# A planner's room at hand-overs: one figure for the whole program, or one for each half chunk of scans

## The chip, the cores and the metric

The kernel runs on one core of one Trainium2 chip. The metric is the time of the program on the device in microseconds, as the median of several runs. All compute engines of the core take part (TensorE, VectorE, ScalarE, GpSimd), and SyncE issues every DMA. Each engine carries out its instructions in the order in which they are written; between engines, semaphores say when an instruction may go on.

## The reference

The reference is one layer of a model: a feed-forward part, a selective-scan part, and the feed-forward part again, each added to what comes in. The input is 4 sequences of 1024 positions with 512 features, in fp32. The feed-forward weights hold only -1, 0 and 1, with a scale for each column. Cut to what matters:

```
x = x + 0.5 * ffn(layernorm(x))
x = x + attn(layernorm(x))
x = x + 0.5 * ffn(layernorm(x))

ffn(x):  hdn = silu((x @ gate_w.T) * gate_s) * ((x @ up_w.T) * up_s)      # 512 -> 1408
         return (hdn @ down_w.T) * down_s                                 # 1408 -> 512
attn(x): h, gate = split(x @ W_in.T)                                      # 1024 channels each
         h = silu(causal_conv(h, 4 taps) + conv_b)
         ts, Bm, Cm = split(h @ Wx.T); each with an rms norm              # 128, 16, 16
         delta = softplus(ts @ Wdt.T + dt_bias)
         s[t] = exp(delta[t] * A) * s[t-1] + delta[t] * Bm[t] * h[t]      # 16 states a channel
         y[t] = sum over states of s[t] * Cm[t]  + D * h[t]
         return (y * silu(gate)) @ Wout.T
```

## The kernel before

The 4096 positions are worked off in 8 chunks of 512 (`TC`); two chunks make one sequence. For each chunk there are these stages: `ffn1` (first feed-forward part), `prep_in` (input projection, convolution, gate, the small projection), `dt0` to `dt3` (softplus for two blocks of 128 channels each), the scan, `post` (gating and output projection) and `ffn2` (second feed-forward part). `main` (line 1096 on) lists the stages in an order in which `post` and `ffn2` run three chunks behind `ffn1`; the results wait in DRAM in between. Set-up finds that the feed-forward weights need no low part, and the program then takes the branch with fewer matmuls; the other branch is planned in the same way and doesn't run. The weights come from DRAM through a ring of three slots (`wring`).

The scan of a chunk has 32 units, one for each group of 512 channels and each of the 16 states. In each unit GpSimd makes two products (L1981, into one of three buffers `sbuf`), ScalarE four exponentials (L1604, into two banks `pa`), VectorE four scans (L1781), TensorE sixteen transposes (L1451, into two banks `pt`), and then the states are weighted and summed: on VectorE (L1792), or, for four of the sixteen states, on ScalarE (L1626) with the sum on GpSimd (L1994). A chunk thus has 128 scans and a half chunk 64; the program has 1024 scans.

On each engine several threads of instructions are merged into one order: `m` (the matrix stages), `c` (convolution), `l` (norms), `d` (softplus), `s` (products, exponentials, scans), `t` (transposes and weighted sums), `z` (set-up). Each thread is in order by itself. The merging is done by `Plan.order` on the host, before the program is built: it keeps a planned clock for each engine, looks at the head of every thread of every engine, works out from the planned times of the semaphores when that head could start, and places the earliest. Ties are broken by the ranks in `FIRST`. A hand-over from another engine or a DMA counts as done at its planned end, plus a latency of the engine that signals (`LATE`), plus the room left there: `SPARE` for five threads, none for SyncE and `z`, and `MARGIN` for all others. Transposes have 0.4, the threads `s` and `t` of ScalarE and GpSimd have 0; so `MARGIN` holds for the matrix stages on all engines, the norms, the convolution and the softplus on ScalarE, VectorE and GpSimd, and the scans and sums on VectorE. The lines:

```
FIRST = {
    "pe": dict(l=0, t=0, m=1),
    "act": dict(l=0, z=1, m=1, c=1, t=3, s=4, d=5),
    "dve": dict(l=0, z=1, m=1, c=1, d=2, t=3, s=4),
    "pool": dict(l=0, m=1, c=1, d=2, t=3, s=4),
    "sp": {},
}
SPARE = {("pe", "t"): 0.4, ("act", "t"): 0.0, ("pool", "t"): 0.0, ("act", "s"): 0.0, ("pool", "s"): 0.0}
MARGIN = 0.12
LATE = {"pe": 0.2, "act": 0.12, "dve": 0.14, "pool": 0.17}
```

The order of SyncE's DMAs comes from the same plan. Nothing of the planned times reaches the chip: only the order does.

Other lines that are spoken of: the subtractions on GpSimd that make the low part of an activation for the matmuls (L1855, L1897), the gate and up matmuls of a feed-forward block (L1370) and the matmuls of the down and output projections (L1382).

Of the kernel before, what the change touches and what calls it, by code (L numbers as in the profile page):

```python
# [70 lines left out]
    "sp": {},  # L71
}
SPARE = {("pe", "t"): 0.4, ("act", "t"): 0.0, ("pool", "t"): 0.0, ("act", "s"): 0.0, ("pool", "s"): 0.0}
MARGIN = 0.12
DWELL = 12.0

WINDOW, BUSY, FULL, HALF_RATE = 3.4133, 3060, 2270.0, 1200.0
# [5 lines left out]
class Unit:  # L83


    def __init__(self, kind, c=None):
        self.kind = kind
        self.c = c
# [117 lines left out]
class Plan:  # L206
# [3 lines left out]
    def __init__(self):  # L210
        self.reach, self.now, self.clock, self.owner = {}, {}, {}, {}
        self.columns = Columns()
        self.table, self.switched, self.dma = None, 0.0, 0.0

    def order(self, threads):
        heads, out = {}, {eng: [] for eng in threads}
        for eng, those in threads.items():
            rank = FIRST[eng]
            heads[eng] = []
            for name in sorted(those, key=lambda x: rank.get(x, 9)):  # L220
                s = Sketch(eng)
                heads[eng].append((name, rank.get(name, 9), s, those[name](s, s)))
            heads[eng] = [h for h in heads[eng] if self.ahead(h)]
        while any(heads.values()):
            best = None
            for eng, those in heads.items():
                free = self.clock.get(eng, 0.0)
                for h in those:
                    name, rank, s, _ = h
                    spare = 0.0 if eng == "sp" or name == "z" else SPARE.get((eng, name), MARGIN)  # L230
                    at = free
                    for sem, value in s.events:
                        r = self.reach.get((sem, value)) if self.now.get(sem, 0) >= value else None
                        if r is None:
                            break
                        at = max(at, r + (0.0 if self.owner[sem] == eng else spare))
                    else:
                        cost = at
                        if eng == "act" and s.table and self.table and s.table != self.table:
                            cost = max(cost, self.switched + (DWELL if s.table == "ln" and name != "l" else 0.0))  # L240
                        cost += 0.01 * rank
                        if best is None or cost < best[0]:
                            best = cost, at, eng, h
            assert best is not None, "the threads wait for each other"
            _, at, eng, h = best
            name, _, s, _ = h
            out[eng].append(name)
            if eng == "sp":
                self.clock[eng] = at + ISSUE
                self.dma = max(self.dma, at + ISSUE) + s.time  # L250
                end = max(self.dma, at) + LAND
            else:
                if eng == "act" and s.table:
                    if self.table and s.table != self.table:
                        at += 1.3
                        self.switched = at
                    self.table = s.table
                end = self.columns.run(at, s.columns) if eng == "pe" else at + s.time
                self.clock[eng] = end
                end += LATE[eng]  # L260
            if s.up is not None:
                sem, by = s.up
                n = self.now.get(sem, 0)
                self.now[sem] = n + by
                self.owner[sem] = None if eng == "sp" else eng
                self.reach[sem, n + by] = max(end, self.reach.get((sem, n), 0.0))
            if not self.ahead(h):
                heads[eng].remove(h)
        return out
# [2071 lines left out]
```

## Time and profile before

| | |
|---|---|
| time, median of 3 runs | 2781.99 us (2776.15 to 2784.97) |
| time of the profiled execution | 2791.47 us |
| its span | 2789.7 us |
| busy: TensorE matmul / weight load | 2386.6 us (86%) / 1961.3 us (70%) |
| busy: VectorE | 2459.0 us (88%) |
| busy: ScalarE | 1757.2 us (63%) |
| busy: GpSimd | 2276.0 us (82%) |
| mean granted TensorE clock | 0.912 |
| DMA | 606.66 MB, mean 217 GB/s |

In the profile PE is the matmul side of TensorE and PEld its weight loads, DVE is VectorE, ACT is ScalarE, POOL is GpSimd and SP is SyncE. A group such as `sbuf<-pa,carry,sbuf` names the tile written and the tiles read. Busy shares are means over the whole span; rows for stretches of it stand further down. A wait is idle time of an engine, put down to what ended it.

### The profile page before, as it was taken

How to read it: one execution, taken by the hardware profiler on the slowest of the kernel's cores; microseconds unless marked ns; L12 is line 12 of the kernel's file. 1: busy time of each engine (PE TensorE's matmuls, PEld its weight loads, DVE VectorE, ACT ScalarE, POOL GpSimd, SP SyncE). 2: the span in 40 equal slices, each digit the busy share in tenths (PEclk: the TensorE clock that was granted, in tenths of full speed). 3: DMA queues.
4: the chain of work that ended last, by engine and by line, in shares of the span. 5: the costliest groups of instructions: out<-in, count | busy, mean ns of one | idle time of the engine just before them, and what ended most of it. 6: DMA issues, size and time to landing. Idle time of an engine off the chain costs nothing. (4 is left out here: it accounts for less than half of the span.)

```text
span 2789.7 us, 38180 instructions
## 1 busy us (share of the span) xinstructions
PE 2386.6 (86%) x12266; PEld 1961.3 (70%) x12266; DVE 2459.0 (88%) x3117; ACT 1757.2 (63%) x2995; POOL 2276.0 (82%) x1385
## 2 busy tenths in 40 slices
PE   7788888788688998899888998899888985699968
PEld 6666676676567876687767886687677763577747
DVE  6669996897899998999979999999999889999972
ACT  5475677676667575776547666676567766465531
POOL 2278679789978999799968999799988999888842
PEclk9899998899789999999999998999998985699979
DMA  8655735848585477846786487846786585366624
GB/s 295 239 201 171 268 126 177 307 125 277 182 270 190 155 261 264 322 146 216 260 291 206 150 282 251 310 148 203 271 283 200 195 280 185 110 215 210 230 92 134
DMA packets 293968, 606.66 MB, mean 217 GB/s; under 512 B 23040, under 2 KB 23808, under 8 KB 293760
## 3 DMA queue, kind: packets, MB, share of 16 engines
q1 hardware_dynamic: 293760, 604.13, 64.2%
q8 instruction: 101, 1.65, 0.2%
q14 instruction: 107, 0.88, 0.1%
HBM read 451.47 MB, written 152.57 MB: 217 GB/s over the span
## 5 line engine op out<-in xcount | busy, mean ns | idle before, releaser
L1981 POOL TENSOR_TENSOR sbuf<-dus,bring 128x1024 f32<-128x1024 f32 x512 | 1219.2, 2397 | 165.9 <-PE pt L1451 101.0
L1604 ACT ACTIVATE pa<-dls,cst 128x512 f32<-128x512 f32 x1024 | 700.2, 691 | 502.5 <-DVE sbuf L1781 494.4
L1451 PE MATMUL pt<-ident,sbuf 128*128 128x128 f32 x4096 | 665.1, 300 | 178.8 <-DVE sbuf L1781 59.8
L1451 PEld LDWEIGHTS pt<-ident,sbuf 128*128 128x128 f32 x4096 | 538.9, 155 | 311.3 <-DVE sbuf L1781 92.7
L1370 PE MATMUL pm<-xT,wring 128*128 128x512 f32 x2816 | 709.2, 400 | 14.3 <-DVE xT L1662 5.3
L1781 DVE TENSOR_TENSOR_SCAN sbuf<-pa,carry,sbuf 128x512 f32<-128x512 f32 x512 | 636.2, 1269 | 19.3 <-ACT pa L1604 10.2
L1781 DVE TENSOR_TENSOR_SCAN sbuf<-pa,sbuf 128x512 f32<-128x512 f32 x512 | 606.7, 1207 | 39.1 <-ACT pa L1604 23.3
L1382 PE MATMUL pm<-wring,act 128*128 128x512 f32 x2176 | 590.0, 414 | 27.6 <-DVE hd L1709 7.9
L1792 DVE SCALAR_TENSOR_TENSOR acc<-pt,cT,acc 128x512 f32<-128x512 f32 x768 | 547.9, 737 | 72.5 <-PE pt L1451 69.2
L1370 PEld LDWEIGHTS pm<-xT,wring 128*128 128x128 f32 x2816 | 518.8, 190 | 116.6 <-issue 13.0
L1382 PEld LDWEIGHTS pm<-wring,act 128*128 128x128 f32 x2176 | 406.0, 195 | 117.9 <-issue 14.2
L1393 PE MATMUL pm<-xT,wring 128*128 128x512 f32 x1512 | 412.8, 422 | 69.7 <-DMA wring<-wsp 29.8
L1855 POOL TENSOR_TENSOR act<-hd,act 128x512 fp32r<-128x512 f32 x240 | 312.0, 1306 | 102.8 <-ACT act L1484 102.0
L1393 PEld LDWEIGHTS pm<-xT,wring 128*128 128x128 f32 x1512 | 293.6, 202 | 137.8 <-DMA wring<-wsp 37.0
L1994 POOL TENSOR_TENSOR acc<-acc,tmp 128x512 f32<-128x512 f32 x192 | 248.1, 1292 | 40.2 <-ACT tmp L1626 39.7
L1480 ACT ACTIVATE th<-pm,csh 128x512 f32<-128x512 f32 x176 | 120.8, 686 | 110.5 <-PE pm L1370 109.4
L1484 ACT ACTIVATE act<-hd 128x512 fp32r<-128x512 f32 x240 | 148.9, 624 | 60.9 <-DVE hd L1709 54.6
L1626 ACT ACTIVATE tmp<-pt,cT 128x512 f32<-128x512 f32 x192 | 131.4, 684 | 75.2 <-POOL acc L1994 61.3
L1667 DVE SCALAR_TENSOR_TENSOR aa<-th,pm 128x512 f32<-128x512 f32 x176 | 117.7, 669 | 43.6 <-ACT th L1480 43.3
L1671 DVE SCALAR_TENSOR_TENSOR hd<-aa,csh,pm 128x512 f32<-128x512 f32 x176 | 129.0, 733 | 16.7 <-PE pm L1370 14.6
L1897 POOL TENSOR_TENSOR act<-hd,act 128x512 fp32r<-128x512 f32 x64 | 82.2, 1287 | 64.6 <-ACT act L1545 64.5
L1407 PE MATMUL pm<-wxs,act 128*128 128x224 f32 x672 | 99.5, 299 | 17.7 <-DVE hd L1731 17.7
(142 smaller groups left out, 2269.4 us busy)
## 6 DMA issues: line engine op xcount, KB each, us to landing
wring<-wsp SPq DMA_DIRECT2D x408, 512.0 KB, 4.4
bring<-b_d SPq DMA_DIRECT2D x256, 256.0 KB, 3.9
xn_d<-tb SPq DMA_DIRECT2D x24, 1024.0 KB, 9.8
xnb<-xn_d SPq DMA_DIRECT2D x19, 1024.0 KB, 7.2
x_d<-tb SPq DMA_DIRECT2D x16, 1024.0 KB, 6.3
u_d<-hd SPq DMA_DIRECT2D x64, 256.0 KB, 6.3
sg_d<-hd SPq DMA_DIRECT2D x64, 256.0 KB, 4.7
tb<-x_d SPq DMA_DIRECT2D x16, 1024.0 KB, 7.0
```

Source lines behind the costliest of these rows:

```text
L1370: ins = e.matmul(pm[b][:, :], wring[:, slot, up if light else pw, k * P:(k + 1) * P], xT[:, px, k, :], start=(pw, px, k) == (0, 0, 0), sto ...
L1382: ins = e.matmul(pm[u.bank[tt]][:, :], act[:, px, u.k, tt * P:(tt + 1) * P], wring[:, u.slot, pw + u.half, :], start=u.first and (pw, px) ...
L1393: ins = e.matmul(pm[u.bank][:, :], wring[:, u.slot, pw, k * P:(k + 1) * P], xT[:, px, k, :], start=(pw, px, k) == (0, 0, 0), stop=end)
L1451: ins = e.matmul(pt[u.pt[tt]][:, k * P:(k + 1) * P], sbuf[:, u.s3, k, tt * P:(tt + 1) * P], ident[:, :], is_transpose=True, start=True, st ...
L1484: e.activation(act[:, 0, u.k, :], hd[:, u.h, :], ACT.Copy).then_inc(S.a_hi, 1)
L1604: e.activation(pa[k % 2][:, :], dls[:, k, :], ACT.Exp, scale=col(C_A + (4 * u.ig + k) * N + u.n)).then_inc(S.a_exp, 1)
L1626: e.activation(dst, pt[u.pt[tt]][:, :], ACT.Copy, scale=cT[:, u.c % 4, tt, u.n:u.n + 1]).then_inc(S.a_cmul, 1)
L1781: e.tensor_tensor_scan(d, pa[k % 2][:, :], d, init, ALU.mult, ALU.add).then_inc(S.v_scan, 1)
L1792: e.scalar_tensor_tensor(acc[:, tt, :], pt[u.pt[tt]][:, :], cT[:, u.c % 4, tt, u.n:u.n + 1], acc[:, tt, :], ALU.mult, ALU.add).then_inc(S. ...
L1855: e.tensor_tensor(act[:, 1, u.k, :], hd[:, u.h, :], act[:, 0, u.k, :], ALU.subtract).then_inc(S.g_lo, 1)
L1981: e.tensor_tensor(sbuf[:, u.s3, h * m:(h + 1) * m, :], dus[:, h * m:(h + 1) * m, :], bring[:, u.s2:u.s2 + 1, :].broadcast_to([P, m, TC]), ...
L1994: e.tensor_tensor(acc[:, tt, :], acc[:, tt, :], tmp[:, :], ALU.add).then_inc(S.g_cadd, 1)
```

## The change

`MARGIN` becomes a list of 17 figures. While the program is planned, the planner counts the scans that it has placed on VectorE: place 0 of the list holds until the first one is placed, place 1 for scans 1 to 64 (the first half of chunk 0), place 2 for the second half of chunk 0, and so on; place 16 holds for the last 64 scans and what comes after them. Set-up is planned by the same planner and uses place 0. Places 0, 2, 3, 4, 6, 7 and 9 keep the old figure; places 1, 10 and 11 become 0.3, 12 and 13 become 0.4, 8 and 16 become 0.18, 5 and 14 become 0, and 15 becomes 0.09. `SPARE`, `FIRST` and `LATE` stay as they are. The diff:

```diff
--- before.py
+++ after.py
@@ -71,7 +71,8 @@
     "sp": {},
 }
 SPARE = {("pe", "t"): 0.4, ("act", "t"): 0.0, ("pool", "t"): 0.0, ("act", "s"): 0.0, ("pool", "s"): 0.0}
-MARGIN = 0.12
+
+MARGIN = (0.12, 0.3, 0.12, 0.12, 0.12, 0.0, 0.12, 0.12, 0.18, 0.12, 0.3, 0.3, 0.4, 0.4, 0.0, 0.09, 0.18)
 DWELL = 12.0
 
 WINDOW, BUSY, FULL, HALF_RATE = 3.4133, 3060, 2270.0, 1200.0
@@ -210,7 +211,7 @@
     def __init__(self):
         self.reach, self.now, self.clock, self.owner = {}, {}, {}, {}
         self.columns = Columns()
-        self.table, self.switched, self.dma = None, 0.0, 0.0
+        self.table, self.switched, self.dma, self.scans = None, 0.0, 0.0, 0
 
     def order(self, threads):
         heads, out = {}, {eng: [] for eng in threads}
@@ -222,12 +223,12 @@
                 heads[eng].append((name, rank.get(name, 9), s, those[name](s, s)))
             heads[eng] = [h for h in heads[eng] if self.ahead(h)]
         while any(heads.values()):
-            best = None
+            best, margin = None, MARGIN[min((self.scans + 63) // 64, 16)]
             for eng, those in heads.items():
                 free = self.clock.get(eng, 0.0)
                 for h in those:
                     name, rank, s, _ = h
-                    spare = 0.0 if eng == "sp" or name == "z" else SPARE.get((eng, name), MARGIN)
+                    spare = 0.0 if eng == "sp" or name == "z" else SPARE.get((eng, name), margin)
                     at = free
                     for sem, value in s.events:
                         r = self.reach.get((sem, value)) if self.now.get(sem, 0) >= value else None
@@ -245,6 +246,7 @@
             _, at, eng, h = best
             name, _, s, _ = h
             out[eng].append(name)
+            self.scans += (eng, name) == ("dve", "s")
             if eng == "sp":
                 self.clock[eng] = at + ISSUE
                 self.dma = max(self.dma, at + ISSUE) + s.time
```

## Rows read from the trace of the kernel before

**Rows 1.** Busy time by stretches, cut at every 64th scan: start:end, length, engines.
```profile
core 0: us, PE busy (x) PEld busy (x) DVE busy (x) ACT busy (x) POOL busy (x), PEclk, DMA share, GB/s
0.00:179.60 179.60, 136.42 (x602) 113.57 (x603) 101.18 (x199) 95.54 (x174) 58.87 (x67) 0.91 0.73 260
179.60:340.90 161.30, 137.68 (x697) 112.47 (x697) 154.47 (x191) 107.11 (x187) 131.90 (x76) 0.92 0.61 205
340.90:521.90 181.00, 156.72 (x804) 130.27 (x803) 151.05 (x197) 135.04 (x236) 157.73 (x96) 0.89 0.56 185
521.90:691.70 169.80, 143.68 (x789) 118.88 (x788) 151.44 (x190) 107.29 (x186) 143.52 (x92) 0.95 0.64 218
691.70:844.00 152.30, 117.07 (x531) 92.03 (x530) 140.64 (x172) 101.25 (x163) 129.50 (x78) 0.80 0.70 234
844.00:983.70 139.70, 129.60 (x746) 109.92 (x745) 136.95 (x166) 90.68 (x186) 125.01 (x75) 0.98 0.54 178
983.70:1157.30 173.60, 151.99 (x772) 122.62 (x771) 158.03 (x213) 113.72 (x181) 150.02 (x92) 0.96 0.79 279
1157.30:1303.90 146.60, 136.20 (x783) 114.27 (x782) 142.91 (x171) 103.40 (x181) 134.46 (x85) 1.00 0.58 191
1303.90:1497.40 193.50, 169.34 (x828) 136.43 (x826) 169.14 (x220) 124.72 (x200) 158.37 (x96) 0.93 0.78 264
1497.40:1643.40 146.00, 139.98 (x792) 118.60 (x793) 139.27 (x169) 105.09 (x196) 138.89 (x82) 0.98 0.59 187
1643.40:1815.00 171.60, 148.82 (x748) 121.48 (x746) 158.41 (x217) 110.13 (x177) 147.10 (x92) 0.91 0.83 288
1815.00:1958.40 143.40, 137.63 (x775) 115.97 (x775) 139.62 (x163) 101.62 (x179) 136.47 (x83) 0.99 0.54 176
1958.40:2123.90 165.50, 142.40 (x731) 115.57 (x729) 156.42 (x197) 107.13 (x173) 144.04 (x86) 0.94 0.79 271
2123.90:2285.70 161.80, 141.97 (x768) 118.25 (x769) 141.14 (x170) 111.14 (x203) 147.43 (x87) 0.91 0.63 213
2285.70:2404.40 118.70, 68.74 (x299) 52.66 (x296) 110.90 (x128) 70.78 (x115) 111.98 (x59) 0.60 0.51 180
2404.40:2553.20 148.80, 134.14 (x696) 108.92 (x697) 142.64 (x172) 84.82 (x131) 126.27 (x70) 0.91 0.57 183
2553.20:2681.90 128.70, 108.19 (x560) 89.27 (x558) 125.02 (x142) 66.75 (x104) 110.97 (x64) 0.88 0.59 195
2681.90:2789.70 107.80, 86.04 (x370) 70.11 (x368) 39.82 (x60) 20.93 (x34) 23.50 (x21) 0.88 0.40 126
```

**Rows 2.** Waits of VectorE from first to last scan: total us, times, longest.
```profile
DVE acc L1792 <- PE pt L1451: 68.2, 54, 8.4
DVE sbuf L1781 <- ACT pa L1604: 33.5, 51, 3.5
DVE sbuf L1781 <- POOL sbuf L1981: 22.3, 18, 4.3
```

**Rows 3.** Timeline in half chunk 8: start us, us, instruction, idle before and releaser.
```profile
1404.88 2.40 POOL L1918 TENSOR_TENSOR spw<-spx,spw 128x1024 f32<-128x1024 f32 x1 [2.55 <-DMA spw<-u_d]
...
1408.63 0.69 ACT L1626 ACTIVATE tmp<-pt,cT 128x512 f32<-128x512 f32 x1 [4.29 <-POOL acc L1994]
...
1410.22 0.75 DVE L1792 SCALAR_TENSOR_TENSOR acc<-pt,cT,acc 128x512 f32<-128x512 f32 x1 [7.22 <-PE pt L1451]
```

**Rows 4.** Timeline of TensorE around the last scan's end.
```profile
2653.31 1.18 PE L1382 MATMUL pm<-wring,act 128*128 128x512 f32 x4
...
2718.34 42.59 PE L1370 MATMUL pm<-xT,wring 128*128 128x512 f32 x176 [2.66 <-DVE xT L1662]
```

**Rows 5.** Timeline in half chunk 13: a hand-over from TensorE to VectorE.
```profile
2220.81 0.63 PE L1451 MATMUL pt<-ident,sbuf 128*128 128x128 f32 x4
...
2221.48 0.75 DVE L1792 SCALAR_TENSOR_TENSOR acc<-pt,cT,acc 128x512 f32<-128x512 f32 x1 [1.66 <-PE pt L1451]
```

**Rows 6.** Waits of GpSimd's products, whole span: total us, times, longest.
```profile
POOL sbuf L1981 <- PE pt L1451: 101.0, 50, 8.6
```

## The prediction, made before the changed kernel ran

> **What bounds the kernel now.** I read the page first: TensorE, VectorE and GpSimd are all busy for 82 to 88% of the span, so no average names the limit. Then I read the busy time by stretches, cut at every 64th scan [rows 1]. The first row is all that comes before the first scan, the next sixteen are the half chunks of scans, the last is what follows the last scan. What to see there: VectorE's column against the length of each row. In the half chunks 1, 5, 7, 9, 11, 12, 15 and 16 VectorE is busy for 94.5 to 98%, and in no half chunk for less than 83%. Length less busy time is VectorE's idle time: 6.8, 30.0, 18.4, 11.7, 2.8, 15.6, 3.7, 24.4, 6.7, 13.2, 3.8, 9.1, 20.7, 7.8, 6.2 and 3.7 us for half chunks 1 to 16, 184 us in all. So the span can be written as one sum: 179.6 us up to the first scan, 2318 us of VectorE's work between the first and the last scan, 184 us in which it idles there, and 107.8 us behind the last scan, 2789.7 together. TensorE has up to 0.96 of a half chunk in the rows 9 and 11, so it runs close beside VectorE there; but its idle time is larger than VectorE's in the other stretches apart from 2, 8, 9 and 13.
>
> Next I read what ends VectorE's idle time between the first and the last scan [rows 2]: 68.2 us are waits of the accumulation (L1792) for transposes of the scanned states on TensorE, 33.5 us waits of the scans (L1781) for the exponentials of ScalarE, 22.3 us for the products of GpSimd. These are few and long: the 54 waits for transposes have a mean of 1.3 us and a longest of 8.4 us. One of them, in half chunk 8, shows how they arise [rows 3]: GpSimd sat 2.55 us at the head of its queue for a DMA, the sum of the states stood behind that, ScalarE's next copy waited for the sum, the transposes for the copy's bank, and VectorE stood still for 7.22 us although other work existed. The written order was not wrong about what was needed; it was wrong about when things would be there.
>
> What stands behind the last scan is of another kind. TensorE ended the matmuls that can be done ahead at 2654.5 us, 27 us before the last scan ends at 2681.9, and the last feed-forward block runs there as 42.59 us of matmuls without interruption [rows 4]. It follows the last scan whatever order was chosen before it.
>
> **The change part by part.** *The instructions.* No instruction, wait, buffer, DMA or tile is added or removed; the order is worked out before the program runs. That term is 0, with no range, because nothing of it runs on the chip.
>
> *Set-up and opening.* Place 0 of the new figures is 0.12 as before, and it holds until the planner has placed the first scan. So the 179.6 us ahead of the first scan keep their order, term 0. The 107.8 us behind the last scan are placed with 0.18 in place of 0.12, but there is one chain left and nothing to choose from: term 0.
>
> *What a larger figure does.* The planner adds the figure to the planned time at which an instruction may follow one of another engine or a DMA. On the chip the hand-over itself is much shorter: transposes that end at 2221.44 us release VectorE at 2221.48 [rows 5], 0.04 us, where the plan has 0.2 and the figure on top. So the figure isn't needed for the hand-over; it is room against drift between the plan and the chip. With 0.3 or 0.4 an instruction whose input has been there for longer is taken first, and VectorE gets its transposes and exponentials with more in hand; the price is that the plan believes chains to be slower than they are. The waits that can go are those of [rows 2]; those in the rows 3 manner, with a DMA that is microseconds late, are not covered by 0.3 us of room, but they are dealt anew when the order around them changes. In the same move SP's queue is dealt anew, for its order comes out of the same plan.
>
> *Half chunks with more room* (1, 8, 10, 11, 12, 13 and 16: 0.3, 0.18, 0.3, 0.3, 0.4, 0.4, 0.18). They hold 81.7 of the 184 us. What can they come to? The nearest rows are the other half chunks of the same kind at 0.12: the first halves (1, 3, ... 15) have a median idle time of 6.5 us, the second halves (2, 4, ... 16) of 12.4 us. Half chunks 8 and 13, at 24.4 and 20.7, stand far above: brought to their medians they give 12.0 and 14.2 us. Half chunk 10 gives 0.8. Those that stand under their median may be dealt a worse order: 11 loses 2.7 and 12 loses 3.3; 1 is at the median, and 16, which has only the last scans to place, I leave alone. Sum: 21 us gained. Bounds: if all seven came down to the best of their kind (2.8 and 3.7) they would give 59 us; if all came up to the worst of their kind (20.7 and 30.0) they would lose 100 us.
>
> *Half chunks with less room* (5, 14 and 15: 0, 0 and 0.09). They idle for 16.8 us now. With no room VectorE meets more short waits; I take each to its median, 3.7 and 4.6 us lost at 5 and 14, nothing at 15: 8 us lost. Bounds: 8 us gained at the best of their kind, 55 us lost at the worst.
>
> *Half chunks with the old figure* (2, 3, 4, 6, 7 and 9). The first pick that differs lies in half chunk 1, and each plan goes on from the last one's state, so these are dealt anew too. Half chunks 2, 3 and 6 stand 17.6, 11.9 and 3.2 us above their medians, 7 stands 2.8 below, 4 and 9 are within 1 us. Nothing in the change aims at them, so I take half of the balance of 30 us: 15 us gained. Bounds: 67 us gained, 66 us lost, by the best and worst of their kind.
>
> *Sum.* 21 + 15 - 8 = 28 us of idle time less. Not all of it reaches the end, for where VectorE idles less TensorE and GpSimd come next: in half chunks 9 and 11 TensorE is at 0.96 and GpSimd at 0.95 already [rows 1]. I take seven tenths, 20 us. The profiled execution took 2791.47 us, which becomes 2771.5; it stands 9.5 us above the median of the runs, 2781.99, so the time to be measured is 2762 us, 0.7% faster.
>
> **The rivals.** *Nothing that can be measured.* The figures move by 0.06 to 0.28 us where the waits of [rows 2] have means of 0.7 to 1.3 us, and eight half chunks are full to 95%. If the waits go from one place to another without a balance, the time is 2782 us, between 2774 and 2790. This takes in that the order hardly changes at all, which I can't exclude from a profile.
>
> *Slower: products get ahead of the subtractions on GpSimd.* GpSimd's products (L1981) have a figure of their own, zero, and keep it, while its subtractions for the next matmuls (L1855, L1897) get 0.3 or 0.4 in half chunks 1 and 10 to 13. Against those the products look earlier than before and are put ahead. On the chip GpSimd works in the written order, and a product waits at the head of its queue until TensorE has emptied one of the three buffers: 101.0 us in 50 waits, longest 8.6 [rows 6], about three to a half chunk with a mean of 2.0 us. Should these double in the five half chunks, GpSimd stands still for 15 x 2.0 = 30 us more, with the subtractions queued behind it, the matmuls waiting for those, and the transposes waiting behind the matmuls. If two thirds of that reach VectorE with none of the gain, the time is 2802 us. It decides from the point where it outweighs the 20 us above: for it speaks that GpSimd is busy for 91 to 95% of half chunks 11 and 13; against it that in 1, 10 and 12 it has 21 to 29 us idle.
>
> *Slower at the end:* work of TensorE that is planned too late piles up behind the last scan. It has 50 us of idle time in half chunk 14 and ends 27 us ahead [rows 1, 4], so only what goes beyond 27 us is paid there. I count it with the rival before.
>
> *Slower by the clock.* In half chunk 14 TensorE is busy for 68.74 of 118.7 us and the granted clock is 0.60, near the lower of its two levels, 1.2 GHz of 2.4; one matmul takes 68.74 / 299 = 230 ns there, against 141.97 / 768 = 185 ns in half chunk 13 at 0.91 [rows 1], with somewhat different kinds in the two. If the larger room spreads TensorE's work in one of the half chunks 10 to 13 thinner, so that its clock falls likewise, its matmuls need up to 1.25 times 142, or 177 us, 16 us more than half chunk 13 is long now; the time would be 2798 us without the gain. Against it: in half chunk 14, at that clock, VectorE idled for 7.8 us only, for there was little TensorE work. The Trainium skill ("TensorE: Matmul & The Clock Gate", Part 1: The HAM clock gate) says that the slow clock is the default state and that activity releases it; rows 7 and 14 of the half chunks (clock 1.00 and 0.60) agree with it. By that rule the gain is lost wherever the new order leaves TensorE longer gaps; by the rows it is lost only where TensorE also holds VectorE up.
>
> **How the numbers follow.** About 0.3%, 8 us, is what a measurement of this kernel can tell from no change. Forecast, faster: 0.52, with a range of its own from 2722 to 2773 (its far end is the 60 us by which the sum grows if the half chunks with the old figure give the whole 30 and those with more room half of their 59, all of it reaching the end). Nothing measurable: 0.22. Slower: 0.26, of which 0.20 for the products with what piles up at the end, around 2802, and 0.06 for the clock, 2798. The range leaves out the worse half of the slower cases, some 0.13, and a little at the low end: 2722 to 2800.
>
> **What would show it.** Right: the idle time of VectorE between the first and the last scan falls from 184 to about 160 us, most of it in half chunks 8, 13, 2 and 3, and the waits of L1792 for transposes fall from 68 to about 50 us, while the stretches before the first and behind the last scan keep 179.6 and 107.8 us within 2 us. Wrong: GpSimd's waits for transposes rise over 130 us (the products' rival), or half chunks 5 and 14 idle for over 20 us together, or the stretch behind the last scan is longer.

## The result, and the profile after

| | before | changed |
|---|---|---|
| time, median | 2785.11 us (10 runs) | 2769.09 us (10 runs) |
| range of the runs | 2776.15 to 2801.91 | 2763.39 to 2784.03 |
| ratio to before | | 0.9948, 95% interval 0.9929 to 0.9967 |
| profiled execution | 2791.47 us | 2764.55 us |
| its span | 2789.7 us | 2762.7 us |
| VectorE busy | 2459.0 us | 2458.1 us |
| mean granted TensorE clock | 0.912 | 0.918 |

The change makes the kernel 0.5% faster. The two profiled executions lie 27 us apart, the medians 16 us: the one of before is 6.4 us over its median, the changed one 4.5 us under its own. So single half chunks below are read with that scatter in mind.

The busy time by stretches of the changed kernel, cut as in [rows 1] at every 64th scan (start:end, length, then each engine's busy time):

```profile
core 0: us, PE busy (x) PEld busy (x) DVE busy (x) ACT busy (x) POOL busy (x), PEclk, DMA share, GB/s
0.00:179.80 179.80, 136.58 (x603) 113.39 (x604) 101.26 (x200) 95.62 (x174) 58.87 (x67) 0.90 0.73 259
179.80:338.90 159.10, 134.27 (x687) 108.72 (x686) 153.67 (x188) 106.53 (x183) 131.62 (x75) 0.95 0.63 206
338.90:517.70 178.80, 155.14 (x829) 129.41 (x829) 153.67 (x201) 135.69 (x242) 159.17 (x96) 0.93 0.57 189
517.70:685.90 168.20, 146.17 (x778) 119.22 (x777) 151.34 (x190) 108.48 (x187) 145.06 (x93) 0.94 0.66 226
685.90:845.80 159.90, 123.94 (x584) 97.95 (x583) 146.93 (x182) 109.52 (x180) 133.76 (x80) 0.86 0.67 236
845.80:980.80 135.00, 126.11 (x726) 107.46 (x725) 132.33 (x160) 88.41 (x177) 119.96 (x72) 0.96 0.53 175
980.80:1155.00 174.20, 156.78 (x792) 126.46 (x791) 161.25 (x222) 116.05 (x184) 153.31 (x94) 0.95 0.83 282
1155.00:1303.40 148.40, 139.70 (x790) 117.43 (x789) 141.47 (x167) 103.36 (x181) 139.47 (x87) 0.99 0.56 184
1303.40:1484.30 180.90, 152.91 (x757) 124.20 (x756) 165.78 (x215) 115.53 (x189) 148.25 (x92) 0.89 0.83 279
1484.30:1627.40 143.10, 138.29 (x793) 116.98 (x792) 136.06 (x163) 103.57 (x194) 136.94 (x80) 0.99 0.55 177
1627.40:1790.70 163.30, 144.83 (x733) 117.82 (x732) 157.03 (x214) 108.01 (x175) 143.61 (x88) 0.93 0.84 289
1790.70:1939.00 148.30, 138.42 (x785) 117.04 (x784) 141.15 (x167) 103.56 (x182) 141.13 (x88) 0.98 0.59 187
1939.00:2099.40 160.40, 139.95 (x717) 114.34 (x716) 154.19 (x193) 104.33 (x167) 141.77 (x84) 0.93 0.82 274
2099.40:2254.40 155.00, 134.33 (x743) 111.67 (x742) 141.98 (x174) 109.78 (x205) 143.43 (x86) 0.94 0.62 208
2254.40:2382.60 128.20, 77.79 (x354) 60.60 (x353) 113.38 (x132) 76.99 (x122) 118.20 (x62) 0.65 0.56 194
2382.60:2528.40 145.80, 132.56 (x695) 107.98 (x694) 141.81 (x172) 84.53 (x129) 126.03 (x70) 0.92 0.58 186
2528.40:2656.50 128.10, 107.75 (x556) 88.73 (x554) 124.28 (x141) 66.55 (x104) 110.85 (x64) 0.88 0.58 196
2656.50:2762.70 106.20, 84.27 (x373) 68.67 (x372) 40.55 (x61) 20.93 (x34) 23.49 (x21) 0.90 0.41 127
```

The first and the last row are those of before within 1.6 us: 179.8 and 106.2 us against 179.6 and 107.8. Nearly all that changed lies between the first and the last scan, where length less VectorE's busy time gives 160 us of idle time in place of 184. Most of that fall stands in half chunks 8 (24.4 to 15.1), 13 (20.7 to 13.0) and 10 (13.2 to 6.3); half chunk 14 rose from 7.8 to 14.8.

VectorE's waits from the first to the last scan, in total, times and longest, the counterpart of [rows 2] (the line numbers of the changed kernel are 2 higher):

```profile
DVE acc L1794 <- PE pt L1453: 51.5, 47, 6.5
DVE sbuf L1783 <- ACT pa L1606: 38.2, 48, 6.1
DVE sbuf L1783 <- POOL sbuf L1983: 18.8, 10, 7.4
```

The waits for transposes fell from 68.2 to 51.5 us; those for exponentials rose by 5. GpSimd's waits for transposes over the whole span, the counterpart of [rows 6]:

```profile
POOL sbuf L1983 <- PE pt L1453: 103.6, 48, 7.7
```

### The profile page after: what moved, and what is told of

The parts are those of the page before. It is cut to its first block and busy times, and to the rows that moved or that the text cites. A ratio compares the mean times of both kernels' runs of the same rounds, so it can differ in the third digit from the quotient of the medians.

```text
span 2762.7 us, 38181 instructions
## 1 busy us (share of the span) xinstructions
PE 2369.8 (86%) x12266; PEld 1948.1 (71%) x12266; DVE 2458.1 (89%) x3117; ACT 1757.4 (64%) x2995; POOL 2274.9 (82%) x1385
## 5 line engine op out<-in xcount | busy, mean ns | idle before, releaser
L1983 POOL TENSOR_TENSOR sbuf<-dus,bring 128x1024 f32<-128x1024 f32 x512 | 1218.6, 2394 | 168.0 <-PE pt L1453 103.6
L1453 PE MATMUL pt<-ident,sbuf 128*128 128x128 f32 x4096 | 652.2, 297 | 191.4 <-DVE sbuf L1783 69.7
L1453 PEld LDWEIGHTS pt<-ident,sbuf 128*128 128x128 f32 x4096 | 528.2, 153 | 323.0 <-DVE sbuf L1783 99.5
L1783 DVE TENSOR_TENSOR_SCAN sbuf<-pa,sbuf 128x512 f32<-128x512 f32 x512 | 605.1, 1206 | 28.4 <-ACT pa L1606 16.5
L1384 PE MATMUL pm<-wring,act 128*128 128x512 f32 x2176 | 581.1, 410 | 29.1 <-DVE hd L1711 9.7
L1673 DVE SCALAR_TENSOR_TENSOR hd<-aa,csh,pm 128x512 f32<-128x512 f32 x176 | 128.9, 732 | 15.9 <-PE pm L1372 14.2
```

The source lines that it names most:

```text
L1384: ins = e.matmul(pm[u.bank[tt]][:, :], act[:, px, u.k, tt * P:(tt + 1) * P], wring[:, u.slot, pw + u.half, :], start=u.first and (pw, px) ...
L1453: ins = e.matmul(pt[u.pt[tt]][:, k * P:(k + 1) * P], sbuf[:, u.s3, k, tt * P:(tt + 1) * P], ident[:, :], is_transpose=True, start=True, st ...
L1783: e.tensor_tensor_scan(d, pa[k % 2][:, :], d, init, ALU.mult, ALU.add).then_inc(S.v_scan, 1)
L1983: e.tensor_tensor(sbuf[:, u.s3, h * m:(h + 1) * m, :], dus[:, h * m:(h + 1) * m, :], bring[:, u.s2:u.s2 + 1, :].broadcast_to([P, m, TC]), ...
```

## The experiments

Two theories were set against each other. Theory 1: a figure acts where it stands, so that a half chunk with more room wastes less. Theory 2: the figures only deal the order anew (after the first pick that differs, every later pick can differ too), each from its place onwards, and the seventeen happen to give a good deal together, that is, a good order. In all kernels place 0 stays at 0.12, so the order of set-up and opening never changes. The planner is deterministic: two kernels with the same figures up to a place have the same order up to there, and their half chunks before it show how far one execution scatters from another.

The table has VectorE's idle time by groups of half chunks, from the profiled execution of each kernel (worked out as above), and the ratio of the times to runs of before that were taken beside it, with its interval. Span less idle time between the scans is 2602 to 2610 us in all fourteen kernels. So the idle time says where time was lost. It doesn't show by itself that VectorE sets the pace: any engine whose work is the same in every order gives the same account, and GpSimd's idle time between the scans falls by as much, from 309 to 284 us.

| kernel | 1 to 7 | 8 | 9 | 10 to 16 | sum | median us | ratio to before |
|---|---|---|---|---|---|---|---|
| before | 89 | 24 | 7 | 64 | 184 | 2784 to 2787 | 1 |
| changed | 83 | 15 | 7 | 55 | 160 | 2769.09 | 0.9948 (0.9929 to 0.9967) |
| e1_place1 | 88 | 8 | 6 | 74 | 177 | 2785.09 | 0.9994 (0.9978 to 1.001) |
| e2_to_place7 | 85 | 8 | 7 | 84 | 184 | 2791.76 | 1.0023 (1.0009 to 1.0037) |
| e3_to_place9 | 80 | 10 | 7 | 67 | 164 | 2783.35 | 0.999 (0.9977 to 1.0003) |
| e4_to_place13 | 87 | 8 | 8 | 58 | 162 | 2775.85 | 0.9964 (0.9948 to 0.9979) |
| e9_room_pool | 84 | 14 | 7 | 64 | 168 | 2774.83 | 0.9959 (0.9942 to 0.9976) |
| e10_room_rest | 84 | 11 | 8 | 72 | 175 | 2779.22 | 0.9976 (0.9962 to 0.9991) |
| e11_only_10_13 | 87 | 22 | 7 | 72 | 188 | 2792.0 | 1.0015 (0.9999 to 1.0032) |
| e5_all_030 | 89 | 11 | 9 | 106 | 216 | 2829.88 | 1.016 (1.0132 to 1.0188) |
| e6_all_0 | 85 | 13 | 9 | 82 | 189 | 2793.58 | 1.0021 (1.0008 to 1.0034) |
| e7_all_013 | 102 | 14 | 11 | 84 | 211 | 2817.58 | 1.0105 (1.0084 to 1.0125) |
| e8_turned | 83 | 14 | 11 | 77 | 185 | 2786.65 | 0.9999 (0.9983 to 1.0016) |
| e12_other_figures | 83 | 7 | 8 | 50 | 148 | 2759.7 | 0.9905 (0.9884 to 0.9926) |

The sums belong to single executions. That of before lies 5 to 7 us over the medians of its runs. That of e3_to_place9 was the quickest of its twelve, 12 us under its median, so its sum flatters it; those of e4_to_place13, e12_other_figures and e5_all_030 were the quickest too, 5 to 6 us under theirs, and those of e6_all_0 and e8_turned lie 7 us over theirs.

**e1_place1: only place 1 changed.**

```diff
-MARGIN = (0.12, 0.3, 0.12, 0.12, 0.12, 0.0, 0.12, 0.12, 0.18, 0.12, 0.3, 0.3, 0.4, 0.4, 0.0, 0.09, 0.18)
+MARGIN = (0.12, 0.3, 0.12, 0.12, 0.12, 0.12, 0.12, 0.12, 0.12, 0.12, 0.12, 0.12, 0.12, 0.12, 0.12, 0.12, 0.12)
```

> Only place 1 becomes 0.3, all others stay at 0.12. VectorE's idle time between the first and the last scan is 184 us before and 160 us in the changed kernel. Theory 1 (a figure acts where it stands): half chunk 1 gains its 1 us, half chunks 2 to 4, planned on from there with 0.12, come as in the changed kernel (25, 17, 13 us idle), and 5 to 16 idle as before, some 115 us: total 175 us, time 0.3% faster. Theory 2 (each place only deals the rest anew): half chunks 5 to 16 come out differently from before by 5 to 15 us each, either way, so that the total is anywhere from 155 to 215 us and the time from 1% faster to 1% slower. Both: half chunks 1 to 4 equal those of the changed kernel within 2 us each, since their order is the same.

Half chunks 8, 10 and 13 of this kernel:

```profile
1311.30:1483.30 172.00, 149.01 (x757) 121.73 (x756) 163.75 (x212) 111.54 (x181) 149.42 (x91) 0.92 0.83 279
...
1622.30:1806.70 184.40, 160.31 (x808) 128.85 (x806) 164.49 (x226) 118.66 (x189) 156.67 (x96) 0.95 0.81 277
...
2126.00:2288.90 162.90, 145.03 (x791) 120.06 (x791) 142.13 (x174) 110.88 (x198) 151.42 (x89) 0.94 0.65 214
```

Half chunk 8 idles for 8 us with the old figure 0.12, in place of 24 before: the one figure at place 1, seven half chunks earlier, dealt it a better order. Half chunk 10 got a worse one, 20 us in place of 13. In sum nothing is gained: 0.9994, and theory 1's 0.3% lies outside the interval. This is theory 2, but weaker than it was forecast: only these two of the half chunks 5 to 16 moved by over 5 us, the other ten by less than 4.

**e2_to_place7 and e3_to_place9: the changed figures up to place 7, and up to place 9.**

```diff
-MARGIN = (0.12, 0.3, 0.12, 0.12, 0.12, 0.0, 0.12, 0.12, 0.18, 0.12, 0.3, 0.3, 0.4, 0.4, 0.0, 0.09, 0.18)
+MARGIN = (0.12, 0.3, 0.12, 0.12, 0.12, 0.0, 0.12, 0.12, 0.12, 0.12, 0.12, 0.12, 0.12, 0.12, 0.12, 0.12, 0.12)  # e2
+MARGIN = (0.12, 0.3, 0.12, 0.12, 0.12, 0.0, 0.12, 0.12, 0.18, 0.12, 0.12, 0.12, 0.12, 0.12, 0.12, 0.12, 0.12)  # e3
```

> Places 1 to 7 as in the changed kernel (0.3 at 1, 0 at 5), 8 to 16 at 0.12. Half chunks 1 to 7 should repeat those of the changed kernel, 83 us idle together. Theory 1: half chunk 8, planned from the same state with 0.12 in place of 0.18, idles for 24 us as before in place of 15, and the time is 0.4 of the change's gain, 0.2% faster than before. Theory 2: half chunk 8 comes anywhere from 8 to 25 us, the rest likewise, and the time is between 1% faster and 0.5% slower.

> Places 1 to 9 as in the changed kernel (0.18 at 8), 10 to 16 at 0.12. Half chunks 1 to 9 should repeat, 105 us idle together. Theory 1: half chunks 10 to 13 idle as before, 13 + 4 + 9 + 21 = 47 us in place of the changed kernel's 33, half chunk 14 at 0.12 idles for 8 in place of 15, and the time is 0.3% faster than before. Theory 2: half chunks 10 to 13 come to 25 to 60 us, with no tie to the figure.

Half chunk 8 of e2:

```profile
1305.60:1478.60 173.00, 152.21 (x759) 124.00 (x758) 164.68 (x213) 114.09 (x187) 146.45 (x91) 0.91 0.82 282
```

It idles for 8.3 us in e2 with 0.12. With 0.18, in one and the same order, it idles for 15.1 us in the changed kernel, 10.0 in e3, 8.3 in e4, 13.8 in e9 and 11.1 in e10. So no gain of 0.18 at place 8 over 0.12 is to be seen there, and this half chunk scatters by up to 7 us between executions of one order. Up to place 9 the changes are worth next to nothing: 0.999, with an interval that holds 1.

Half chunks 8 and 10 to 14 of e3:

```profile
1301.70:1477.30 175.60, 148.18 (x757) 120.32 (x756) 165.64 (x214) 115.08 (x189) 147.85 (x92) 0.93 0.85 287
1620.50:1793.00 172.50, 147.75 (x747) 120.16 (x746) 159.55 (x219) 109.68 (x177) 148.27 (x91) 0.93 0.82 282
1793.00:1945.00 152.00, 142.42 (x805) 120.54 (x804) 144.21 (x170) 103.32 (x182) 140.26 (x87) 0.98 0.57 181
1945.00:2110.20 165.20, 143.05 (x732) 115.90 (x731) 155.42 (x196) 109.81 (x180) 142.42 (x85) 0.94 0.80 274
2110.20:2271.50 161.30, 141.18 (x785) 117.06 (x784) 141.88 (x176) 112.02 (x199) 152.21 (x89) 0.96 0.67 220
2271.50:2388.30 116.80, 61.38 (x264) 46.69 (x263) 107.83 (x120) 67.07 (x112) 105.25 (x57) 0.57 0.48 163
```

In e3 the idle times of half chunks 10 to 14 come as theory 1 had them, 50 us in 10 to 13 (47 forecast) and 9 in 14 (8 forecast); its time does not, 0.1% faster where 0.3% was forecast.

**e4_to_place13: the changed figures up to place 13.**

```diff
-MARGIN = (0.12, 0.3, 0.12, 0.12, 0.12, 0.0, 0.12, 0.12, 0.18, 0.12, 0.3, 0.3, 0.4, 0.4, 0.0, 0.09, 0.18)
+MARGIN = (0.12, 0.3, 0.12, 0.12, 0.12, 0.0, 0.12, 0.12, 0.18, 0.12, 0.3, 0.3, 0.4, 0.4, 0.12, 0.12, 0.12)
```

> Places 1 to 13 as in the changed kernel, 14 to 16 at 0.12 (0, 0.09 and 0.18 there). Half chunks 1 to 13 should repeat. Theory 1: no room costs at half chunk 14, so that it idles for 8 us in place of 15 and 15 and 16 stay near 4: 7 us or 0.25% faster than the changed kernel, 0.75% faster than before. Theory 2: half chunk 14 idles for 8 to 20 us, time within 0.3% of the changed kernel.

Half chunks 10 to 14 of e4:

```profile
1625.00:1789.10 164.10, 145.60 (x734) 117.98 (x733) 157.19 (x215) 108.17 (x175) 143.75 (x88) 0.93 0.84 287
1789.10:1938.30 149.20, 139.02 (x785) 117.58 (x784) 141.23 (x167) 103.60 (x182) 141.06 (x88) 0.98 0.58 186
1938.30:2101.20 162.90, 142.50 (x718) 115.89 (x717) 154.18 (x194) 104.36 (x167) 141.88 (x84) 0.91 0.80 270
2101.20:2254.20 153.00, 130.82 (x743) 108.47 (x741) 141.85 (x173) 109.36 (x205) 141.95 (x85) 0.97 0.63 211
2254.20:2382.20 128.00, 78.59 (x351) 60.33 (x349) 112.98 (x131) 76.94 (x121) 119.86 (x63) 0.63 0.58 193
```

Half chunks 10 to 13 idle for 35 us here against 50 in e3, and the time falls from 0.999 to 0.9964: it is with the figures at 10 to 13 that the gain appears. Half chunk 14 idles for 15 us with 0.12 as it did with 0 in the changed kernel: its 7 us more than before are not the price of having no room there, as theory 1 and I had it; they came from the order of the half chunks ahead of it. The last three figures, 0, 0.09 and 0.18, gain nothing that can be told: 0.9964 without them, 0.9948 with them, with intervals that overlap.

**e9_room_pool and e10_room_rest: which engine's room.** In VectorE's waits of half chunks 10 to 13 one item had all but gone, that for GpSimd's products: 9.3 us in e3, 0.8 in e4. The guess was that more room for GpSimd's other work puts its products ahead. Both kernels have the figures of e4, and in half chunks 10 to 13 the larger room holds for GpSimd alone (e9), or for all but GpSimd (e10):

```diff
-                    spare = 0.0 if eng == "sp" or name == "z" else SPARE.get((eng, name), margin)
+                    room = margin if self.scans <= 576 or eng == "pool" else 0.12      # e10: eng != "pool"
+                    spare = 0.0 if eng == "sp" or name == "z" else SPARE.get((eng, name), room)
```

> As the kernel with places 1 to 13 changed, but in half chunks 10 to 13 the larger room (0.3, 0.3, 0.4, 0.4) holds for GpSimd's subtractions, norms and softplus alone; TensorE, ScalarE and VectorE keep 0.12 there. Theory 1 (the gain comes from GpSimd's products, whose figure is 0, being put ahead of GpSimd's other work): VectorE's waits for products in half chunks 10 to 13 stay near 1 us (9 us with 0.12 throughout, 1 us with the larger room for all), GpSimd's waits for transposes there stay near 30 us, half chunks 10 to 14 idle for about 50 us together, time 0.35% faster than before, as with all engines. Rival (the gain comes from the transposes that TensorE takes earlier against its matmuls, or from VectorE's own choice): VectorE waits for products for some 9 us, half chunks 10 to 14 idle for 59 us, time 0.1% faster than before.

> The counterpart: in half chunks 10 to 13 the larger room holds for TensorE, ScalarE and VectorE, while GpSimd keeps 0.12. Theory 1: VectorE's waits for products in half chunks 10 to 13 come back to 7 to 15 us, half chunks 10 to 14 idle for about 59 us, time 0.1% faster than before. Rival: half chunks 10 to 14 idle for about 50 us, time 0.35% faster than before, and VectorE's waits for transposes fall under 12 us.

VectorE's waits for products in half chunks 10 to 13, e9 first, then e10 (lines 3 higher than before):

```profile
DVE sbuf L1784 <- POOL sbuf L1984: 8.1, 7, 2.9
```

```profile
DVE sbuf L1784 <- POOL sbuf L1984: 2.1, 3, 1.5
```

The guess falls on its own sign: with GpSimd's room alone the waits for products stay at 8.1 us, and they fall to 2.1 when all others have the room. The times go the other way: with GpSimd's room alone the whole gain of e4 is kept (0.9959 against 0.9964), with that of the others the ratio is 0.9976, and the intervals overlap. Half chunks 10 to 14 idle for 55 and 61 us, where 50 or 59 had been forecast. So the runs don't say whose room it is. A wait that goes from one item of the list is not a gain that can be put down to one engine.

Half chunks 13 and 14, e9 first, then e10:

```profile
2111.60:2276.00 164.40, 144.50 (x797) 119.22 (x795) 143.09 (x179) 112.40 (x201) 154.25 (x90) 0.94 0.65 218
2276.00:2389.10 113.10, 60.00 (x248) 45.25 (x248) 104.39 (x114) 65.92 (x109) 102.01 (x55) 0.55 0.47 159
...
2112.00:2269.00 157.00, 133.36 (x742) 109.97 (x741) 142.91 (x174) 110.12 (x206) 141.57 (x85) 0.94 0.62 209
2269.00:2396.50 127.50, 80.68 (x353) 62.27 (x351) 112.75 (x130) 76.09 (x120) 118.95 (x62) 0.62 0.57 193
```

Half chunk 13 looks as if a figure did act where it stands. It idles for 11.2 to 14.1 us in the four kernels in which TensorE, ScalarE and VectorE have the larger room (changed, e4, e10, e11), and for 19.4 to 27.8 in the five in which they have 0.12 from place 10 to 13 (before, e1, e2, e3, e9). But half chunk 14 pays it back: 14.8 to 15.0 us against 7.8 to 9.0. The two together idle for 26.2 to 28.8 us in the four, and in the five for 28.4 to 30.0, in e2 for 36.0: what is gained at one place goes at the next. With 0.13 throughout (e7) they idle for 11.0 and 20.0 us, so it takes no large figure to shift idle time from 13 to 14.

**e11_only_10_13: the same four figures from the state of before.**

```diff
-MARGIN = (0.12, 0.3, 0.12, 0.12, 0.12, 0.0, 0.12, 0.12, 0.18, 0.12, 0.3, 0.3, 0.4, 0.4, 0.0, 0.09, 0.18)
+MARGIN = (0.12, 0.12, 0.12, 0.12, 0.12, 0.12, 0.12, 0.12, 0.12, 0.12, 0.3, 0.3, 0.4, 0.4, 0.12, 0.12, 0.12)
```

> Only places 10 to 13 are changed (0.3, 0.3, 0.4, 0.4), all others stay at 0.12; half chunks 1 to 9 thus keep the order of the kernel before. Theory 1 (the larger room works there from whatever state): VectorE's waits for products in half chunks 10 to 13 fall from 7 us to about 1 us, half chunks 10 to 14 idle for some 50 us in place of 54.6, and the time is 0.2 to 0.4% faster than before. Theory 2 (a new deal, no tie to the figure): half chunks 10 to 14 idle for anything from 45 to 75 us.

Half chunks 10 to 14 of e11:

```profile
1639.50:1805.20 165.70, 141.56 (x703) 113.97 (x702) 150.93 (x205) 104.63 (x168) 139.75 (x86) 0.90 0.80 274
1805.20:1951.70 146.50, 130.35 (x736) 109.83 (x734) 138.69 (x165) 94.16 (x171) 131.38 (x82) 0.95 0.55 174
1951.70:2124.60 172.90, 154.11 (x770) 123.89 (x769) 159.31 (x202) 113.51 (x178) 150.98 (x89) 0.94 0.79 270
2124.60:2282.10 157.50, 136.22 (x759) 111.82 (x758) 144.02 (x175) 111.08 (x208) 145.10 (x86) 0.96 0.63 212
2282.10:2409.10 127.00, 80.00 (x355) 60.78 (x353) 112.20 (x130) 78.44 (x124) 119.17 (x63) 0.66 0.56 192
```

They idle for 64.5 us, against 54.5 before. The four figures that gain 9 us from the one state (58.9 in e3, 49.8 in e4) lose 10 from the other, and the time is 1.0015, with an interval (0.9999 to 1.0032) that leaves out the 0.2 to 0.4% forecast by theory 1. Half chunk 13 idles for less here too, 13.5 us for 20.7, and 14 gives it back, 14.8 for 7.8; 10, 11 and 12 idle for longer. A figure thus has no worth of its own for the time. This is the run that decides against theory 1.

**e5_all_030 and e6_all_0: more room, or none, at places 1 to 16.**

```diff
-MARGIN = (0.12, 0.3, 0.12, 0.12, 0.12, 0.0, 0.12, 0.12, 0.18, 0.12, 0.3, 0.3, 0.4, 0.4, 0.0, 0.09, 0.18)
+MARGIN = (0.12,) + (0.3,) * 16    # e5
+MARGIN = (0.12,) + (0.0,) * 16    # e6
```

> 0.3 at places 1 to 16. Theory 1 (more room for GpSimd's other work puts the products ahead, and this is good everywhere): VectorE's waits for products between the first and the last scan fall from 22 us to under 10 us, and the time is 0.3 to 0.8% faster than before. Theory 2 (it depends on the place, which is why a figure for each is wanted): idle time of the half chunks scatters by 5 to 15 us each, the sum is between 165 and 215 us and the time within 1% either way. Half chunk 1 repeats that of the changed kernel.

> No room anywhere from place 1 on. Theory 1 (room is what helps): the short waits of VectorE grow everywhere and the time is 1% slower or more. Theory 2 (every set of figures deals the order anew, and one deal is better than another whatever the size of the room): within 1% either way. Theory 3 is a sharper form of 2: the written order itself tells, and the planner's own durations and latencies suffice to see it, if they are run through the finished order with no room at all; that ends at 2717.4 us for the kernel before, 2700.2 for the changed one (0.63% less; measured 0.52%) and 2726.0 for this one, so 0.3% slower than before. The planned end with the room counted in is lower than before here, 2717.3 against 2733.4: a reader who took that for the time would expect 0.6% faster.

More room everywhere is 1.6% slower, none is 0.2% slower, 0.12 lies at neither end, and VectorE's waits for products rise in both, to 30 and 43 us. Theory 1 is wrong in both. Theory 2's 1% either way was too narrow for e5, so that 0.3 everywhere could also be a size that costs; the next two kernels bear on that.

**e7_all_013 and e8_turned: a difference of 10 ns, and the same figures in reverse.**

```diff
-MARGIN = (0.12, 0.3, 0.12, 0.12, 0.12, 0.0, 0.12, 0.12, 0.18, 0.12, 0.3, 0.3, 0.4, 0.4, 0.0, 0.09, 0.18)
+MARGIN = (0.12,) + (0.13,) * 16    # e7
+MARGIN = (0.12, 0.18, 0.09, 0.0, 0.4, 0.4, 0.3, 0.3, 0.12, 0.18, 0.12, 0.12, 0.0, 0.12, 0.12, 0.12, 0.3)    # e8
```

> 0.13 in place of 0.12 from place 1 on, a difference of 10 ns at a hand-over. Theory 1 (the size of the room matters): no change, within 0.2%. Theory 2: half chunks differ by 5 to 15 us each from those of before, and the time lies within 1.5% either way. Theory 3: the order run through without room ends at 2750.0 us against 2717.4, so 1.2% slower than before, about 2818 us.

> The sixteen figures of the changed kernel in reverse (place 1 has 0.18, place 16 has 0.3, the two 0.4 at places 4 and 5). Theory 1: as much room in all as in the changed kernel, so about as fast, 0.3 to 0.6% faster than before. Theory 2: within 1% either way. Theory 3: run through without room 2724.1 us against 2717.4, so 0.25% slower than before.

Half chunks 3, 10 and 14 of e7:

```profile
503.00:682.80 179.80, 157.03 (x820) 130.01 (x819) 155.47 (x197) 120.44 (x201) 148.76 (x92) 0.94 0.66 227
...
1637.50:1821.00 183.50, 162.64 (x829) 133.09 (x827) 158.36 (x211) 109.82 (x178) 156.44 (x96) 0.94 0.78 262
...
2291.90:2433.50 141.60, 85.63 (x397) 65.81 (x396) 121.61 (x145) 92.97 (x141) 135.22 (x74) 0.69 0.64 221
```

They idle for 24, 25 and 20 us against 18, 13 and 8 before, and the kernel is 1.05% slower, twice the gain of the whole change, for 10 ns at each hand-over. The reversed figures give no change, where theory 1 had 0.3 to 0.6%. The times don't follow the size of the room: 0 costs 0.2%, 0.13 costs 1.05%. The 0.12 of before is thus better read as a fairly good deal than as a good size.

**e12_other_figures: figures chosen by the finished order.** After the first eight kernels a third theory was formed. The planner's end counts the room as if it were time. But the finished order can be run through once more with the planner's own durations and latencies (`LATE`, `LAND`) and no room: each engine takes its instructions as written, and each starts when its engine is free and the planned signals are there. Its ends, against the 2717.4 us of the order of before, beside what the chip showed:

| kernel | order run through, us | against before | measured |
|---|---|---|---|
| changed | 2700.2 | -0.63% | -0.52% |
| e1 / e2 / e3 / e4 | 2717.5 / 2722.7 / 2712.4 / 2705.7 | 0.00 / +0.20 / -0.19 / -0.43% | -0.06 / +0.23 / -0.10 / -0.36% |
| e9 / e10 / e11 | 2709.0 / 2715.9 / 2722.8 | -0.31 / -0.06 / +0.20% | -0.41 / -0.24 / +0.15% |
| e5 | 2775.2 | +2.12% | +1.60% |
| e6 / e7 / e8, foretold | 2726.0 / 2750.0 / 2724.1 | +0.31 / +1.20 / +0.25% | +0.21 / +1.05 / -0.01% |
| e12, foretold | 2693.6 | -0.88% | -0.95% |

e6, e7, e8 and e12 were foretold in this way; the others were known when the theory was formed. The figures of e12 were chosen on the order alone, as the set, of those tried, whose run-through ends earliest:

```diff
-MARGIN = (0.12, 0.3, 0.12, 0.12, 0.12, 0.0, 0.12, 0.12, 0.18, 0.12, 0.3, 0.3, 0.4, 0.4, 0.0, 0.09, 0.18)
+MARGIN = (0.12, 0.3, 0.12, 0.12, 0.12, 0.0, 0.12, 0.12, 0.12, 0.12, 0.26, 0.0, 0.26, 0.06, 0.0, 0.26, 0.09)
```

> Places 1 to 7 as in the changed kernel, then 0.12, 0.12, 0.26, 0, 0.26, 0.06, 0, 0.26, 0.09: figures chosen because the order that they give, run through without room, ends earliest of those tried, at 2693.6 us (before 2717.4, changed 2700.2). Theory 1: less room in half chunks 11 and 13 than in the changed kernel, so slower than that, about 0.2% faster than before. Theory 2 alone says nothing, within 1%. Theory 3: 0.24% faster than the changed kernel, 0.75 to 0.9% faster than before, about 2762 us.

Half chunks 8, 12 and 14 of e12:

```profile
1304.60:1476.20 171.60, 149.03 (x760) 120.44 (x759) 164.55 (x213) 113.93 (x187) 147.49 (x91) 0.94 0.82 285
...
1936.20:2093.90 157.70, 138.27 (x725) 112.11 (x724) 155.00 (x195) 107.17 (x171) 143.31 (x85) 0.97 0.82 279
...
2249.90:2374.00 124.10, 73.27 (x335) 57.26 (x334) 112.65 (x132) 78.48 (x124) 117.56 (x63) 0.63 0.56 194
```

They idle for 7, 3 and 11 us, the sum is 148 us, and the time is 2759.7 us, 0.9905 of before with an interval that ends just below that of the changed kernel (0.9926 against 0.9929). It is the fastest kernel here. Three of the four forecasts lie within 0.15% of the measurement. That of e8 is off by 0.26% and outside its interval: 0.25% slower was forecast, and nothing was measured. e5, known before, is off by 0.5%.

Theory 2 gave ranges so wide that most results fall into them. What carries weight is that theory 1, in whichever form, missed the time in all ten kernels other than e9 and e10, and that theory 3 named three of four times ahead. Not tested is which engine's order makes the difference; the order of SyncE's DMAs changes with the same plan and was not held apart.

## Why the prediction was right

*What sets the time.* The sum held: 179.6 us of opening, VectorE's work, its idle time, 107.8 us of closing. The opening and the closing stayed within 1.6 us, VectorE's work between the scans within 1.7 us, and the idle time went from 184 to 160 us where the text named about 160 (the sum itself gives 156, or 164 with the seven tenths). In all fourteen kernels the span follows VectorE's idle time within 4 us, which is an account and not a cause, as said above. The other signs came too: half chunks 8, 13, 2 and 3 together gave 23 us, waits for transposes fell to 51.5 us, half chunks 5 and 14 idle for 17.5 us together.

*Half chunks with more room.* Forecast 21 us gained; the profiled executions show 81.6 to 57.0, 25 us. The sum was right, partly by luck: 8 and 13 gave 9.2 and 7.7 where 12.0 and 14.2 were forecast, 10 gave 6.9 where 0.8 was, 12 gained 2.9 where it was to lose 3.3. That a half chunk far above its kind comes down when dealt anew is what e1 and e2 show at half chunk 8; at 13 they don't (20.8 and 27.8 us with 0.12). That the room is what gains is not shown: 0.12 gives the same at place 8, what it takes from 13 comes back at 14, and the figures at 10 to 13 lose from another state (e11).

*Half chunks with less room.* Forecast 8 us lost, measured 4.8: 5 kept its 2.7, 15 gained 2.2, 14 lost 7.0. The reason was wrong: e4 loses the same at 14 with 0.12.

*Half chunks with the old figure.* Forecast 15 us gained, the profiled executions show 4. The order did change there, but half chunk 2 stayed near 25 us in all kernels that share it (23.9 to 26.3). In none of the fourteen kernels does it come below 18.7 us, or half chunk 3 below 15.5, whose kinds have medians of 12.4 and 6.5. So the pull to the median that I had assumed isn't there: these half chunks have a level of their own, and first and second halves are not kinds in that sense.

*Seven tenths reach the end.* This step was wrong. Idle time within the span is a term of the sum, so what goes of it reaches the end in full as long as the other terms stay, and they did. The 24 us of the profiles (27 with the 3 us of the other terms) shrink to 16 us of the medians because the two executions lie on different sides of their medians. Its size, 20 us, came near the 16 for no reason that the prediction gave.

*The rivals.* GpSimd's waits for transposes in half chunks 10 to 13 went from 14.1 to 26.3 us, nearly the doubling that the rival priced. That its products got ahead of its other work is not shown to be the cause: in e10, where GpSimd keeps 0.12, these waits are 33.0 us, in e11, with the larger room, 18.0. The rise cost nothing that can be seen: GpSimd's waits for a DMA (`bring<-b_d`) fell there from 18.3 to 7.8 us, and VectorE idled less. Over the span they stayed at 103.6 us, far from the 130 that would have shown the rival right. The clock did not fall in half chunks 10 to 13: 0.93 to 0.98 against 0.91 to 0.99 [rows 1]. That nothing would be measured came true for the figures up to place 9 (0.999, with 1 in the interval), not for the whole set.

*[Rows 3].* The chain read there stays a reading of one place: the wait for the DMA is 2.55 of VectorE's 7.22 us, and no run tests it.

What I could not have known from the profile is the sign. The rows of before show that 184 us are there to be dealt anew, and how far kinds of half chunks differ; e7 shows that as small a change as 10 ns can lose 1%. The forecast came true because the figures as a set deal a good order, which no row of before shows.

## What to carry to other kernels

In a program whose order comes from a greedy planner, a small change of a planner's figure is a new deal, not an adjustment: judge the whole order, never the figure, and expect a percent or so either way (here from 0.95% faster to 1.6% slower). Run the finished order through the planner's own durations without the slack that was only put in to plan by, and choose by that; here it ranked orders within about 0.3% for small changes, and the chip then needs to time only the best few. Before a gain is put down to one place, time the same figure from another state, and read two executions of one order to see the scatter.

## What the runs showed of the hardware

One order executed several times is not one trace: half chunk 8 idled for 8.3 to 15.1 us in five kernels with the same order up to there, and 35 runs of the kernel before spread from 2776 to 2796 us. Half chunks 1 to 7 were steadier: in the seven kernels that share their order each repeats within 3 us, and in the kernel before and e11 within 4.1. So a difference of under 7 us in a single half chunk of two profiles is to be read with care, best beside other executions of the same order.
